# Another place in time for the scores and the maxima of a self attention pipeline

## The chip, the cores and the metric

The kernel runs on one core of a Trainium2 chip. Time is device time in microseconds (us), of which lower is better. TensorE appears in the profile as PE (its weight loads as PEld), VectorE as DVE, ScalarE as ACT, GpSimd as POOL, SyncE as SP (SPq is the queue in which it issues transfers).

## The reference

Four layers, each a cross attention of x (4 batches, 512 tokens, 128 features, 16 heads of 8) to a short context and then a feed-forward part. The change touches only the self attention inside the last feed-forward part:

```
hn = _layernorm(x, ln1_g, ln1_b)
q = (hn @ wq + bq).reshape(b, s, NH, D).transpose(0, 2, 1, 3)     # k and v likewise
scores = jnp.einsum('bhqd,bhkd->bhqk', q, k) / jnp.sqrt(jnp.float32(D))
attn = jax.nn.softmax(scores, axis=-1)
o = jnp.einsum('bhqk,bhkd->bhqd', attn, v)
x = x + (o @ wo + bo)
hn2 = _layernorm(x, ln2_g, ln2_b).reshape(-1, h)
# then a mixture of 8 experts on hn2, one expert for each token
```

## The kernel before, in words

Self attention is done in 16 sets. Set s is batch s // 4 and four of its 16 heads (one in each 32 partitions). Each set goes through four parts, written as Python generators, one version for each engine:

- `first(s)`: the queries and keys of the four heads are picked out of the batch's projections by matmuls with 0/1 matrices: two pairs of full-array matmuls. ACT copies each result out of PSUM, into QS (part of QB) and KS (part of KB).
- `second(s)`: the raw products, queries by keys, from which only the maximum of each row is taken. Eight pieces; each is a pair of matmuls of 32 rows (line 177, PS<-KB,QB) into a pair of PSUM banks, and one TENSOR_REDUCE on DVE (line 1832) over both banks.
- `maxima(s)`: PE transposes the maxima (line 888), ACT copies them (line 1297), SP issues four small transfers (line 2142) that put them beside the queries in QS. They cancel the row's maximum inside the next product.
- `third(s)`: the scores proper, keys by queries, 16 matmuls of 32 rows (PS<-QB,KB), one for each exponential on ACT (line 1306). They use three PSUM banks in turn, 4 to 6, so a score waits for the exponential of three scores before. The first waits for the transfers of the maxima.
- `fourth(s)`: the values. Four pieces of eight 128x32 matmuls (PS<-PT,RB, PS<-CX,RB and so on, by where the exponentials lie), added up in bank 7; then ACT copies the result to OT (line 1314).

The order of the work is not left to the hardware: each engine's program is written once, in a fixed order. `order` runs 19 steps; step i takes `first(i)`, `second(i-1)`, `third(i-2)` with `maxima(i-2)`, and `fourth(i-3)`. `weave` merges them: each stream has a list of times (a fraction of the step) for its pieces, and the piece with the smallest time comes next, of equal times that of the stream named first. The same lists order every engine. Within an engine everything is in order, so a piece that waits holds up all behind it. Raw products, firsts and transposes share PSUM banks 0 to 3, given out in turn; whoever takes one waits until its last reader is done.

Three steps also hold `self_norms` (layer norm on DVE and POOL, transpose on PE at line 837, three projections, for the next batch), three of the others `tail4` (division and output projection), three `route3` (routing), one `place3`. Steps without these are called plain here: five of them run from one transpose of maxima to the next, beginning at 868.09, 886.08, 903.21, 987.87 and 1080.35 us (the third and the fourth end with the first layer norm work of the step behind them).

Of the kernel before, what the change touches and what calls it, by code (L numbers as in the profile page):

```python
# [144 lines left out]
def by_turns(*streams):  # L145
    live = list(streams)
    while live:
        for s in list(live):
            try:
                next(s)  # L150
                yield
            except StopIteration:
                live.remove(s)


def idle(n):
# [8 lines left out]
def program(nc, A, out):  # L165
    with ExitStack() as ctx:
# [2131 lines left out]
        def order(norm, ahead, front, back, tail, prepare, route, capacity, l2_prepare, self_norms, first, second, maxima, third, fourth, tail4,  # L2298
# [52 lines left out]
            for i in range(19):  # L2351
                b, g = i // 4, i % 4
                streams = []
                if i < 16:
                    streams.append((first(i), [0.03, 0.09]))
                if 1 <= i <= 16:
                    streams.append((second(i - 1), [0.01 + 0.122 * n for n in range(8)]))
                if 2 <= i <= 17:
                    streams.append((maxima(i - 2), [0.07]))
                    streams.append((third(i - 2), [0.25 + 0.046 * n for n in range(16)]))  # L2360
                if i >= 3:
                    streams.append((fourth(i - 3), [0.0, 0.06, 0.12, 0.18, 0.5]))
                if i == 0:
                    streams.append((tail(23), 36))
                if i >= 7 and g == 3:
                    streams.append((tail4((i - 7) // 4), [0.1, 0.16, 0.22, 0.28, 0.43, 0.57, 0.7]))
                if g == 2 and b < 3:
                    streams.append((self_norms(b + 1), [0.02, 0.1, 0.12, 0.2, 0.22, 0.3, 0.32, 0.4, 0.55, 0.56, 0.67, 0.75, 0.83]))
                if i in (8, 12, 16):
                    streams.append((route3((i - 8) // 4), [0.02, 0.1, 0.12, 0.2, 0.32, 0.33, 0.45, 0.46, 0.49, 0.51, 0.53, 0.56, 0.59,  # L2370
                                                           0.62, 0.78, 0.79, 0.8, 0.92, 0.95]))
                if i == 14:
                    streams.append((place3(0), 20))
                weave(*streams)
# [6 lines left out]

            weave((experts3(0), 60), (last_route(), 75))
            weave((experts3(1), 60), (by_turns(gather3(0), gather3(1)), 12, 0.4))
            weave((by_turns(gather3(2), gather3(3)), 1))

# [115 lines left out]
```

## Time and profile before

| | |
|---|---|
| median of 3 runs | 1297.91 us (1297.84 to 1298.52) |
| the profiled execution | 1297.73 us, of which 1295.8 us are its span |
| mean granted clock of TensorE | 0.814 of full |
| PE busy | 1070.6 us (83%) |
| DVE busy | 636.6 us (49%) |
| ACT busy | 436.5 us (34%) |
| self attention, first to last transpose of maxima | 839.56 to 1161.72 us |
| the last chain, share by engine | PE 69%, DVE 16%, ACT 5%, issue 4%, DMA 2% |

How to read it: the span is from the first instruction to the last; the rest of the profiled time lies around it. The clock is what was granted to TensorE: 1.00 is 2.4 GHz, 0.50 is 1.2 GHz, and a value between is a mix in time. The start of a matmul and the start of the next tell what it cost; the busy time of a matmul contains its way through the array and overlaps the next. A row of a timeline is: start, length, engine, line, operation, what is written and read, shapes, count, and in brackets the idle time before and what ended it. A row of windows is: from and to, length, then for PE, PEld, DVE, ACT and POOL the busy time and the number of instructions, the clock, the transfers' share and GB/s. A row of the chain is start, length, what.

### The profile page before, as it was taken

What the parts mean: (1) busy time and instruction counts of PE and PEld (TensorE: products, weight loads), DVE (VectorE), ACT (ScalarE), POOL (GpSimd) and SP (SyncE); (2) the same over time, 40 slices, a digit from 0 to 9 for tenths busy, and PEclk for the clock granted to TensorE, in tenths of its full rate; (3) what the DMA queues carried; (4) which work ended last, traced back from release to release, by engine and by line L of the source; (5) the groups of instructions that cost most, each with busy time, mean ns of one, the idle gap of its engine ahead of it and who ended that gap; (6) DMA issues with size and microseconds to landing.
All of it is one profiled execution on the core that took longest, in us unless ns stands there. A gap on an engine that the chain in (4) does not pass through costs nothing.

```text
span 1295.8 us, 14774 instructions
## 1 busy us (share of the span) xinstructions
PE 1070.6 (83%) x5560; PEld 570.4 (44%) x5560; DVE 636.6 (49%) x1651; ACT 436.5 (34%) x842; POOL 139.9 (11%) x136
## 2 busy tenths in 40 slices
PE   4788999999986873874988887789899889888983
PEld 2344566665633432662753333333333333334753
DVE  5345656554644543227433434555665564653532
ACT  2333433232242230112222222245645454544431
POOL 1000000000001112015211001000100100200222
PEclk7689999999987765897796888766686676867987
DMA  9500000000030000111010000000000000001122
GB/s 296 163 1 1 1 1 1 1 1 1 21 110 1 8 6 24 47 55 27 2 39 1 1 1 1 0 1 1 1 1 1 1 1 1 17 2 31 41 62 71
DMA packets 31358, 33.71 MB, mean 26 GB/s; under 512 B 4053, under 2 KB 22893, under 8 KB 31160
## 3 DMA queue, kind: packets, MB, share of 16 engines
q1 hardware_dynamic: 29240, 28.99, 7.2%
q0 software_dynamic: 2048, 3.79, 1.0%
q8 instruction: 44, 0.72, 0.2%
q14 instruction: 26, 0.21, 0.1%
HBM read 23.31 MB, written 9.70 MB: 25 GB/s over the span
## 4 chain that ended last, share of the span: by engine, by line
PE 69%; DVE 16%; ACT 5%; issue 4%; DMA 2%; POOL 2%; SPq 1%; POOLq 0%; DVEq 0%; ACTq 0%
PE PS L177 63%; DVE KB L1501 3%; DVE KB L1832 3%; PE PS L611 3%; DVE Ht L1403 1%; POOL OT L2039 1%; DVE OT L1542 1%; ACT CX L1306 1%; PE PS L1010 1%; SPq L2142 1%; DMA QB<-KB 1%; DVE st L1390 1%; DVE CX L1542 1%; PE PS L619 1%; POOL ve L2022 1%
## 5 line engine op out<-in xcount | busy, mean ns | idle before, releaser
L1832 DVE TENSOR_REDUCE KB<-PS 128x2 fp32r<-128x1024 f32 x128 | 154.4, 1223 | 108.1 <-PE PS L177 107.8
L1182 ACT ACTIVATE PT<-PS 77x512 f32<-77x512 f32 x192 | 98.0, 590 | 162.4 <-PE PS L177 162.4
L177 PE MATMUL PS<-CX 32*77 32x512 f32 (+2 forms) x896 | 135.6, 616 | 18.2 <-DVE OT L1542 7.6
L177 PE MATMUL PS<-QB,KB 32*128 32x512 f32 x256 | 118.1, 628 | 16.7 <-DMA QB<-KB 10.0
L177 PE MATMUL PS<-HT,RA 128*128 128x512 f32 x288 | 131.5, 599 | 0.0
L2022 POOL TENSOR_TENSOR ve<-ve,nh 128x4 f32<-128x4 f32 x40 | 41.4, 1035 | 685.6 <-DVE ve L1398 685.6
L1501 DVE TENSOR_REDUCE KB<-PS 128x16 fp32r<-128x1232 f32 x48 | 69.1, 1440 | 76.1 <-PE PS L177 75.8
L177 PEld LDWEIGHTS PS<-RA,PT 128*128 128x128 f32 x816 | 98.6, 193 | 16.0 <-issue 16.0
L177 PE MATMUL PS<-RA,PT 128*128 128x128 f32 (+1 forms) x816 | 102.7, 277 | 1.4 <-DVE PT L1951 1.1
L177 PE MATMUL PS<-KB,QB 32*128 32x512 f32 x256 | 82.8, 623 | 15.5 <-DVE KB L1832 4.4
L1216 ACT ACTIVATE PT<-PS 128x512 f32<-128x512 f32 x72 | 42.9, 597 | 127.7 <-PE PS L177 127.7
L177 PEld LDWEIGHTS PS<-QB,KB 32*128 32x128 f32 x256 | 51.2, 234 | 75.5 <-ACT PT L1306 20.4
L177 PEld LDWEIGHTS PS<-CX 32*128 32x128 f32 (+1 forms) x896 | 50.3, 204 | 68.0 <-issue 23.5
L1669 DVE TENSOR_TENSOR PT<-PT,PS 128x512 f32<-128x512 f32 x72 | 49.5, 687 | 57.0 <-PE PS L177 48.0
L177 PEld LDWEIGHTS PS<-HT,RA 128*128 128x128 f32 x288 | 52.4, 193 | 54.0 <-issue 52.9
L1306 ACT ACTIVATE PT<-PS 128x512 f32<-128x512 f32 x112 | 60.0, 614 | 27.8 <-PE PS L177 27.5
L177 PE MATMUL PS<-PT,VB 77*32 77x512 f32 x384 | 56.5, 664 | 6.8 <-ACT CX L1130 3.0
L177 PEld LDWEIGHTS PS<-KB,QB 32*128 32x128 f32 x256 | 30.9, 231 | 65.1 <-issue 26.0
L177 PE MATMUL PS<-PT,RB 128*32 128x512 f32 x224 | 56.5, 843 | 0.0
L177 PE MATMUL PS<-KB 32*77 32x512 f32 x192 | 56.5, 1024 | 0.0
L177 PE MATMUL PS<-HT,S 128*128 128x512 f32 x56 | 43.9, 885 | 15.1 <-DVE KB L1501 10.8
L1306 ACT ACTIVATE CX<-PS 128x512 f32<-128x512 f32 x78 | 42.1, 607 | 28.5 <-PE PS L177 28.2
(260 smaller groups left out, 1563.7 us busy)
## 6 DMA issues: line engine op xcount, KB each, us to landing
RA<-in_l_w SPq DMA_DIRECT2D x1, 2304.0 KB, 10.9
RB<-in_l_w SPq DMA_DIRECT2D x1, 2048.0 KB, 15.0
RA<-in_l_w SPq DMA_DIRECT2D x1, 2048.0 KB, 8.6
d<-OT SPq DMA_DIRECT2D x2, 960.0 KB, 9.2
RB<-d SPq DMA_DIRECT2D x6, 256.0 KB, 3.0
o<-PT SPq DMA_DIRECT2D x6, 256.0 KB, 2.3
dbuf<-OT SPq DMA_DIRECT2D x2, 640.0 KB, 5.3
X<-in_x SPq DMA_DIRECT2D x4, 256.0 KB, 4.4
```

The costliest lines, as they stand in the source:

```text
L177: return e.matmul(o, l, r, start=first, stop=last, skip_group_check=True)
L611: m = e.transpose(PS[:, k, 128 * hg:128 * hg + 128], outputs_at(key, hg)[:, 128 * j:128 * j + 128], ident[:, :])
L619: m = e.transpose(PS[:, k, 128 * j:128 * j + 128], ON[:, 256 * j + 128 * c:256 * j + 128 * c + 128], ident[:, :])
L1010: m = e.transpose(PS[:, k, 128 * c:128 * c + 128], slot[i % 3][:, 128 * c:128 * c + 128], ident[:, :])
L1182: e.activation(slot[s][0:NK, :], PS[0:NK, 4 + j, :], ACT.Exp, bias=0.0, scale=a.scale).then_inc(*expd(i, r, j))
L1216: e.activation(slot[s], PS[:, banks.of(silu, i, x, c), :], ACT.Silu).then_inc(*silu(i, x, c))
L1306: e.activation(exps[p], PS[:, banks.of(expd, "s", s, c, j), :], ACT.Exp, bias=0.0, scale=a4.scale).then_inc(*expd("s", s, c, j))
L1501: e.tensor_reduce(o, PS[:, 0:4, 0:308].rearrange("p i (r k) -> p i r k", k=NK), AX, ALU.max).then_inc(*rmax(i, t))
L1542: e.tensor_copy(outputs_at((i,), r), PS[:, 0, :]).then_inc(*otc(i, r))
L1669: e.tensor_tensor(P, P, PS[:, banks.of(glu, i, x, c), :], ALU.mult).then_inc(*glu(i, x, c))
L1832: e.tensor_reduce(o, PS[:, k:k + 2, :], AX, ALU.max).then_inc(*rmax("s", s, t, p2))
L2022: e.tensor_tensor(ve[:, 8 * par + 4:8 * par + 8], ve[:, 8 * par:8 * par + 4], nh[:, :], ALU.pow).then_inc(*rstd(*key))
```

## The change

The four parts stay as they are; only the times in `order` change, and with them the order of the instructions on PE, DVE and ACT. The programs of SP and POOL have the same instructions in the same order. `part` is new: it takes n pieces of a generator and leaves the rest for later. Now `maxima(i-1)` stands at the end of step i, behind the raw products of the same set, and not early in the step after. `third` of a set is spread over two steps: 12 scores from 0.28 to 0.97 of one step, the last four from 0.03 to 0.22 of the next. `fourth` begins at 0.26, behind them. `first` goes from the beginning of the step to 0.55 and 0.67, and the last five pieces of `self_norms` move back by 0.1 to 0.13.

```diff
+def part(g, n):
+
+    for _ in range(n):
+        try:
+            next(g)
+        except StopIteration:
+            return
+        yield
...
                 if i < 16:
-                    streams.append((first(i), [0.03, 0.09]))
+                    streams.append((first(i), [0.55, 0.67]))
                 if 1 <= i <= 16:
-                    streams.append((second(i - 1), [0.01 + 0.122 * n for n in range(8)]))
+                    streams.append((maxima(i - 1), [0.97]))
+                    streams.append((second(i - 1), [0.01 + 0.118 * n for n in range(8)]))
+                if i >= 3:
+                    streams.append((part(scores, 5), [0.03 + 0.0625 * n for n in range(5)]))
+                    streams.append((fourth(i - 3), [0.26, 0.32, 0.38, 0.44, 0.62]))
                 if 2 <= i <= 17:
-                    streams.append((maxima(i - 2), [0.07]))
-                    streams.append((third(i - 2), [0.25 + 0.046 * n for n in range(16)]))
-                if i >= 3:
-                    streams.append((fourth(i - 3), [0.0, 0.06, 0.12, 0.18, 0.5]))
+                    scores = third(i - 2)
+                    streams.append((part(scores, 12), [0.28 + 0.0625 * n for n in range(12)]))
...
                 if g == 2 and b < 3:
-                    streams.append((self_norms(b + 1), [0.02, 0.1, 0.12, 0.2, 0.22, 0.3, 0.32, 0.4, 0.55, 0.56, 0.67, 0.75, 0.83]))
+                    streams.append((self_norms(b + 1), [0.02, 0.1, 0.12, 0.2, 0.22, 0.3, 0.32, 0.4, 0.66, 0.67, 0.8, 0.88, 0.95]))
```

Every line number of the changed kernel is 10 higher. The first place is PE around the transpose of the maxima in a plain step. Before, with what each instruction waits for (rmax is a reduce, mq the transfers of the maxima, qact and kact the copies of the firsts, mts the copy of the maxima, expd an exponential):

```order
L888 MATMUL PS<-ident,KB 16x128
L177 MATMUL PS<-KB,RR 128x512 [waits rmax]
L177 MATMUL PS<-KB,RR 128x512
L177 MATMUL PS<-PT,RB 32x512 x4
L177 MATMUL PS<-KB,QB 128x512 [waits kact]
L177 MATMUL PS<-KB,QB 128x512
L177 MATMUL PS<-PT,RB 32x512 [waits expd]
L177 MATMUL PS<-PT,RB 32x512
L177 MATMUL PS<-MT,RB 32x512
L177 MATMUL PS<-mkb,RB 32x512
L177 MATMUL PS<-QB,KB 128x512 [waits mq1]
L177 MATMUL PS<-KB,QB 128x512 [waits qact,mts]
```

Between the transpose and the first score of its set stood a first, two pieces of values and a raw pair. The same place after the change:

```order
L187 MATMUL PS<-QB,KB 128x512 [waits expd]
L187 MATMUL PS<-KB,QB 128x512 [waits rmax]
L187 MATMUL PS<-KB,QB 128x512
L187 MATMUL PS<-QB,KB 128x512 [waits expd] x3
L898 MATMUL PS<-ident,KB 16x128 [waits rmax]
L187 MATMUL PS<-KB,QB 128x512 [waits mts]
L187 MATMUL PS<-KB,QB 128x512
L187 MATMUL PS<-QB,KB 128x512 [waits expd] x2
L187 MATMUL PS<-KB,QB 128x512 x2
L187 MATMUL PS<-QB,KB 128x512 [waits expd] x2
L187 MATMUL PS<-KB,QB 128x512 [waits rmax]
L187 MATMUL PS<-KB,QB 128x512
```

The transpose now stands three scores behind the last raw pair and waits for its reduce; the raw pair behind it waits for ACT's copy of the maxima, and the third raw pair for the reduce of the first. Three raw pairs and four scores of the set before stand behind it, and then the values. The second place is PE in the values of a plain step. Before:

```order
L177 MATMUL PS<-CX,RB 32x512 [waits ots]
L177 MATMUL PS<-CX,RB 32x512 x3
L177 MATMUL PS<-KB,QB 128x512 [waits rmax]
L177 MATMUL PS<-KB,QB 128x512
L177 MATMUL PS<-QB,RR 128x512 [waits rmax]
L177 MATMUL PS<-QB,RR 128x512
L177 MATMUL PS<-CX,RB 32x512 x2
L177 MATMUL PS<-PT,RB 32x512 x2
L888 MATMUL PS<-ident,KB 16x128
```

Values and firsts stood side by side, with one raw pair and the transpose between them and no score. After:

```order
L187 MATMUL PS<-CX,RB 32x512 [waits ots]
L187 MATMUL PS<-CX,RB 32x512 x3
L187 MATMUL PS<-QB,KB 128x512 [waits expd,mq1]
L187 MATMUL PS<-CX,RB 32x512 x2
L187 MATMUL PS<-PT,RB 32x512 x2
L187 MATMUL PS<-QB,KB 128x512
L187 MATMUL PS<-KB,QB 128x512 [waits rmax]
L187 MATMUL PS<-KB,QB 128x512
L187 MATMUL PS<-PT,RB 32x512 x4
L187 MATMUL PS<-QB,KB 128x512
L187 MATMUL PS<-PT,RB 32x512 x2
```

A score stands behind every piece of values. The two firsts follow later, each between a score, a raw pair and a score (third place):

```order
L187 MATMUL PS<-QB,KB 128x512 [waits expd]
L187 MATMUL PS<-QB,RR 128x512 [waits rmax]
L187 MATMUL PS<-QB,RR 128x512
L187 MATMUL PS<-QB,KB 128x512 [waits expd]
L187 MATMUL PS<-KB,QB 128x512 [waits qact]
L187 MATMUL PS<-KB,QB 128x512
L187 MATMUL PS<-QB,KB 128x512 [waits expd]
L187 MATMUL PS<-KB,RR 128x512 [waits rmax]
L187 MATMUL PS<-KB,RR 128x512
```

Of 16 scores in a plain step, seven now stand in this stretch of values and firsts and nine around the transpose.

## Rows read from the trace of the kernel before

**Rows 1.** Windows by step: length, busy us (instructions) by engine, clock, DMA

```profile
868.09:886.08 17.99, 16.52 (x73) 5.91 (x70) 9.69 (x8) 10.00 (x20) 0.00 (x0) 0.68 0.01 2
886.08:903.21 17.13, 16.29 (x73) 5.80 (x69) 9.57 (x8) 10.00 (x20) 0.00 (x0) 0.73 0.00 0
903.21:920.26 17.05, 15.58 (x73) 6.17 (x69) 10.28 (x12) 10.00 (x20) 0.00 (x0) 0.70 0.01 1
920.26:943.57 23.31, 18.85 (x89) 8.08 (x86) 15.94 (x37) 12.28 (x23) 3.29 (x3) 0.78 0.00 1
...
987.87:1006.18 18.31, 17.55 (x74) 5.74 (x70) 10.89 (x17) 10.00 (x20) 0.13 (x1) 0.69 0.00 0
1006.18:1034.79 28.61, 24.24 (x90) 8.83 (x87) 15.27 (x31) 12.61 (x23) 3.15 (x3) 0.62 0.00 1
...
1080.35:1099.03 18.68, 17.91 (x75) 6.37 (x71) 10.14 (x11) 10.00 (x20) 0.00 (x0) 0.68 0.00 0
...
sum 322.16, PE 287.11 PEld 116.00 DVE 190.95 ACT 163.27 POOL 24.69; mean PE 19.14 PEld 7.73 DVE 12.73 ACT 10.88 POOL 1.65
```

**Rows 2.** Timeline of PE, 882.3 to 886.1 us, low clock

```profile
882.34 0.79 PE L177 MATMUL PS<-KB,QB 32*128 32x512 f32 x2
883.06 1.22 PE L177 MATMUL PS<-QB,RR 128*128 128x512 f32 x2
884.21 1.94 PE L177 MATMUL PS<-PT,RB 128*32 128x512 f32 x8
886.08 0.38 PE L888 MATMUL PS<-ident,KB 128*16 128x128 f32 x1
```

**Rows 3.** Timeline of PE, 903.2 to 907.4 us, high clock, and the wait

```profile
903.25 0.71 PE L177 MATMUL PS<-KB,RR 128*128 128x512 f32 x2
903.89 1.07 PE L177 MATMUL PS<-PT,RB 128*32 128x512 f32 x8
904.89 0.50 PE L177 MATMUL PS<-KB,QB 32*128 32x512 f32 x2
905.32 0.62 PE L177 MATMUL PS<-PT,RB 128*32 128x512 f32 x2
...
907.33 0.50 PE L177 MATMUL PS<-QB,KB 32*128 32x512 f32 x1 [0.94 <-DMA QB<-KB]
```

**Rows 4.** Timeline of PE: a raw pair with two scores

```profile
861.45 0.79 PE L177 MATMUL PS<-KB,QB 32*128 32x512 f32 x2 [0.84 <-DVE KB L1818]
...
862.59 1.06 PE L177 MATMUL PS<-PT,RB 128*32 128x512 f32 x1
```

**Rows 5.** Timeline of ACT in the stretch of scores

```profile
894.18 4.11 ACT L1306 ACTIVATE PT<-PS 128x512 f32<-128x512 f32 x8
```

**Rows 6.** Timeline of DVE: the maxima of two raw pairs

```profile
905.43 1.23 DVE L1832 TENSOR_REDUCE KB<-PS 128x2 fp32r<-128x1024 f32 x1 [2.86 <-PE PS L177]
908.10 2.36 DVE L1832 TENSOR_REDUCE KB<-PS 128x2 fp32r<-128x1024 f32 x2 [1.45 <-PE PS L177]
```

**Rows 7.** Chain that ended last, 903.5 to 907.3 us

```profile
903.53 0.28 ACT KB L1297
...
905.67 1.61 DMA QB<-KB
```

**Rows 8.** Waits from 839.56 to 1161.72 us: total, times, longest

```profile
PEld PS L177 <- DMA QB<-KB: 17.4, 11, 2.2
PE PS L177 <- DMA QB<-KB: 8.0, 8, 1.7
PE PS L837 <- DVE Ht L1403: 5.8, 3, 2.3
```

**Rows 9.** Windows between changes of clock, columns as in rows 1

```profile
880.48:888.39 7.91, 7.91 (x32) 1.90 (x31) 1.61 (x2) 2.25 (x5) 0.00 (x0) 0.50 0.01 2
...
902.05:908.87 6.82, 5.53 (x38) 1.56 (x37) 2.52 (x3) 2.56 (x6) 0.00 (x0) 1.00 0.01 1
...
898.57:902.05 3.48, 3.48 (x13) 0.99 (x12) 1.10 (x2) 0.71 (x2) 0.00 (x0) 0.50 0.00 0
```

## The prediction, as it was put on record

> **What bounds the kernel now.** I read the windows from one transpose of maxima to the next first [rows 1], since the change lies between 839.56 and 1161.72 us and nowhere else: 15 such steps, 322.16 us in sum. The five plain ones take 17.99, 17.13, 17.05, 18.31 and 18.68 us, mean 17.83, with PE at work for 15.6 to 17.9 us of each, DVE for about 10 and ACT for 10.00. So PE bounds them. Their clock is only 0.68 to 0.73. Two of the three steps with `self_norms` stand there too, 23.31 and 28.61 us, at 0.78 and 0.62.
>
> The second view is PE's timeline at both levels of the clock, where the start of the next matmul gives the price. At 1.2 GHz [rows 2] a raw pair costs 0.72 us (882.34 to 883.06), a first 1.15 (to 884.21), a piece of values 1.87 (to 886.08). At 2.4 GHz [rows 3] a first costs 0.64, values 1.00, a raw pair 0.43. A raw pair with two scores costs 1.14 at the low level (861.45 to 862.59) [rows 4]; for the high one I take the sum of a pair and half as much again, 0.65.
>
> The third view is ACT [rows 5]: eight exponentials in a row begin at 894.18 and last 4.11 us, some 0.50 each. While scores stand together (16 of them, and a copy, 8.3 us by this) PE goes at ACT's pace, and it is all the same whether its clock is high or low. Outside that stretch a step has four pieces of values, two firsts and three raw pairs, 6.6 us at the high level and 11.9 at the low.
>
> The fourth view is the transfer of the maxima. From the transpose (903.21, the end of the second window in rows 1) to the end of the transfers (905.67 + 1.61) 4.07 us go by [rows 7], and PE waits at the first score [rows 3]: 0.94 us there, 8.0 us in eight cases on the matmuls and 17.4 us in eleven on their weight loads (the same waits partly, so not to be added) [rows 8].
>
> The fifth is the clock [rows 9]. It was low while values and firsts ran without a pause from 880.48 to 888.39 and from 898.57 to 902.05, and rose behind these 7.9 and 3.5 us; the high stretch from 902.05 lasted 6.82 us and ended in the scores. So PE's being busy is not what raises it here.
>
> **The change, part by part.** No instruction is added or removed. What I work out is the length of a plain step after the change, in two parts.
>
> Around the transpose stand nine scores and five raw pairs, from the end of the second first to the first piece of values. ACT needs 9 x 0.50 = 4.5 us. The chain of DVE is longer. The raw pair behind the first waits for ACT's copy of that first: 903.89 to 904.89, 1.00 us [rows 3]. Its reduce starts 0.54 us after the pair (905.43), and two reduces in a row take 2.36 us [rows 6]: 3.90 us. Now the transpose, which waits for the second of them, and behind it a raw pair that waits for ACT's copy of the maxima: 903.21 to 903.53 + 0.28, 0.60 us with 0.05 to get there [rows 7]: 4.55. The third raw pair of the new set needs the first one's bank: 0.54 + 1.23 for that reduce, then the pair itself 0.43: 6.8 us, and 7.1 at the low level. I take 6.9. Here the DVE takes over from ACT as what is late, and this part depends little on the clock.
>
> The stretch of values and firsts holds, in order: values, score, values, score with raw pair, values, score, values, then score-pair-score, first, score-pair-score, first. A score by itself has no row between two full-array pieces; its bounds are nothing (under a neighbour, as in rows 4, where two scores add 0.42) and a whole raw pair, 0.43 or 0.72. I take the whole, since full-array work on both sides leaves it no neighbour. High: 4 x 1.00 + 3 x 0.43 + 2 x 0.65 + 2 x 0.64 = 7.9 us. Low: 4 x 1.87 + 3 x 0.72 + 2 x 1.14 + 2 x 1.15 = 14.2 us. The raw pair behind the first of the two firsts waits for its copy on ACT, 0.3 us more than the score in between covers at the high level.
>
> The Trainium skill, page "TensorE: Matmul & The Clock Gate", section "Part 3: Packing small matmuls", says that matmuls of 32 rows in different row groups run at once, while a lone one takes as long as one of 128 rows. By it the three lone scores, which ran under raw pairs at ACT's pace before, now cost their full price; the rows of a pair agree (0.72 for one pair, 1.14 with two scores more). Without it the step would be 1.3 to 2.2 us shorter than what follows. It speaks against the change.
>
> So a plain step is 6.9 + 7.9 + 0.3 = 15.1 us at the high level throughout and 7.1 + 14.2 = 21.3 at the low. Which share is low? If the clock rises as long after the first values as before, on the mean of 7.9 and 3.5, at 5.7 us, the stretch is 5.7 + (1 - 5.7 / 14.2) x 7.9 = 10.4 us, and the high level need last only 4.7 us more, less than the 6.82 seen. The step is 6.9 + 10.4 + 0.3 = 17.6 us, against 17.83: -0.2 us. Over 15 steps (the ten with extra work have the same frame) that is -3 us. What is gained is mostly paid back: the wait for the maxima is nearly gone (from the transpose to the first score of its set there are now 0.65, some 2.3 and a piece of values, 3.9 us at the high level and 4.8 at the low, against the 4.07 needed), and ACT's pace no longer sets 8 us of a step, but the low clock now falls on work that PE's clock decides.
>
> In the three steps with `self_norms` the transpose at line 837 waited 5.8 us in three times for the norm on DVE [rows 8]. It stood 0.15 of a step behind that norm and now stands 0.26 behind, which is 2 us more or better: I take -5 us, bounds 0 and -5.8. Its four transposes and the projections now stand beside the firsts, in the part of the step that I expect at the high level; in the two such steps shown they ran at 0.78 and 0.62. These steps are 5.5 to 10.8 us longer than a plain one; a tenth of three times that, -2 us, bounds -8 and +3. `tail4`, `route3` and `place3` keep their times, and I leave them at nothing; they depend on DVE, which is at work for 190.95 of the 322.16 us [rows 1], and on their neighbours, so +-3.
>
> The sum against the profiled execution: 1297.73 - 3 - 5 - 2 = 1287.7 us. The median of the runs is 0.2 above that execution: 1288 us.
>
> **The rivals.** *The clock rises later.* Each piece of values has a score behind it now, and the firsts are cut off from the values; if what raises the clock is full-array work standing close, it comes late or never. The place is the stretch of values in each step. If it rises only behind all four pieces, at 9.6 us, the stretch is 9.6 + 2.6 = 12.2 and the step 19.4 us, +1.6: +24, less 5 for the norms' wait, 1317 us; in half of the steps 1305. With no rise at all the step is 21.3 us and the kernel 1345. A plain step is as long as before when the rise comes at 6.1 us, and with the gain of the norms the kernel is slower only from 7 us on. For it: the step of 880.48 needed 7.9 us of values and firsts with no score in between. Against it: that of 898.57 needed 3.5. As one figure, 1308 us.
>
> *The clock stays high.* Scores alone, where PE idles at ACT's pace, are what ended the high stretches; they are never alone in the middle of a step now. Then a plain step is 15.1 us: 15 x -2.7 = -41, -7 for the norms, 1250 us. Against it: 6.9 us of each step still hold only 32-row work at DVE's pace, as long as the high stretch from 902.05 lasted in all. The same page of the Trainium skill, section "Why this matters for your kernels", advises to keep TensorE busy without a break for the full clock; by that this case would be the likely one. The trace does not agree: PE was busy for all of 7.91 us from 880.48 at 0.50.
>
> *Nothing is gained.* The new waits (the raw pair for the copy of the maxima, the transpose for the reduce, pairs for the copies of the firsts) come to just what the transfers cost, and the norm finds another thing to wait for, such as its bank: 1298 us. For it: the raw pair at 861.45 waited 0.84 us for a reader of its bank [rows 4], and still would. Against it: two separate gains must be cancelled.
>
> **How the numbers follow.** Forecast 0.45, the clock rises later 0.27, stays high 0.13, nothing gained 0.15. About 0.2% (2.6 us) is what a measurement tells from no change. Faster: 0.43 of the forecast's, all of the high clock's, and 0.02 of the last: 0.58. Same: 0.02 and 0.11: 0.13. Slower: 0.27 and 0.02: 0.29. The forecast's own range is 1280 to 1296, a clock that rises 1 us earlier or later (0.44 us in each of 15 steps, 7 us). The range for 8 in 10 reaches down a part of the way to the high clock and up over half of the late one: 1263 to 1312.
>
> **What would show it.** Right: between the second first and the first values 6.5 to 7.5 us, the transpose waiting there for the reduce; no wait of a score for the transfers over 0.5 us; the transpose at line 847 without a wait; plain steps of 16.5 to 18.5 us that have the clock rise among the values. Wrong: plain steps over 19 us at a clock near 0.55, or near 15 us at over 0.9; raw pairs that wait over 1 us for the copies of the firsts; a lone score that costs nothing.

## The result, and the profile after

The changed kernel takes 1324.32 us (median of four runs, 1318.76 to 1332.28), the kernel before in the same session 1297.88 (1291.48 to 1298.52): a ratio of 1.022, interval 1.016 to 1.028. It is slower by 2.2%, clear of the noise (whether by more than 2% is not). The forecast was 1288, and the time lies above the range as well (1263 to 1312). All numbers on a kernel's steps below come from one profiled execution of it, here one of 1325.54 us.

First the windows from one transpose of maxima to the next, as in [rows 1]: the five plain steps, the two steps with `self_norms`, one with `route3`, and the sum of all 15.

```profile
860.20:880.18 19.98, 17.12 (x71) 5.41 (x70) 10.18 (x9) 11.31 (x22) 0.00 (x0) 0.70 0.00 1
880.18:902.98 22.80, 20.59 (x69) 6.44 (x70) 9.52 (x8) 10.85 (x20) 0.00 (x0) 0.50 0.00 1
902.98:922.03 19.05, 16.30 (x69) 5.09 (x70) 9.52 (x8) 10.42 (x20) 0.00 (x0) 0.68 0.00 0
922.03:942.77 20.74, 18.55 (x85) 6.79 (x85) 15.83 (x39) 11.60 (x22) 3.31 (x3) 0.82 0.01 2
...
967.40:996.83 29.43, 28.20 (x97) 12.43 (x98) 13.86 (x32) 11.88 (x21) 1.02 (x1) 0.50 0.00 1
996.83:1019.22 22.39, 21.14 (x70) 6.96 (x70) 10.21 (x9) 11.33 (x21) 0.00 (x0) 0.50 0.00 1
1019.22:1040.74 21.52, 19.32 (x86) 6.92 (x86) 15.83 (x39) 11.59 (x22) 3.29 (x3) 0.78 0.01 2
...
1089.20:1111.59 22.39, 21.14 (x71) 6.96 (x71) 10.21 (x9) 11.33 (x21) 0.00 (x0) 0.50 0.00 1
...
sum 345.44, PE 303.05 PEld 116.80 DVE 191.30 ACT 166.97 POOL 24.73; mean PE 20.20 PEld 7.79 DVE 12.75 ACT 11.13 POOL 1.65
```

The 15 steps take 345.44 us against 322.16, 23.3 more of the 27.9 by which the spans differ (1323.7 against 1295.8). The same matmuls keep PE busy for 303.05 us instead of 287.11, 15.9 us more, and PE's idle time grows by 7.3 (42.4 against 35.1); as much as that is added in the three steps with `tail4` alone (11.7 against 4.3). By kind of step: the five plain ones 106.6 us against 89.2 (+17.5), the seven with `tail4`, `route3` or `place3` 173.5 against 152.6 (+20.9), the three with `self_norms` 65.4 against 80.5 (-15.1). In three of the five plain steps the third number from the right is 0.50: PE's clock is at 1.2 GHz from end to end.

Such a step in the timeline of PE (start, duration, operation), from its first piece of values:

```profile
1000.05 1.94 PE L187 MATMUL PS<-PT,RB 128*32 128x512 f32 x8
1001.92 0.79 PE L187 MATMUL PS<-QB,KB 32*128 32x512 f32 x1
1002.64 1.07 PE L187 MATMUL PS<-PT,RB 128*32 128x512 f32 x3
...
1007.10 0.79 PE L187 MATMUL PS<-QB,KB 32*128 32x512 f32 x1
1007.82 1.94 PE L187 MATMUL PS<-CX,RB 128*32 128x512 f32 x8
1009.68 0.79 PE L187 MATMUL PS<-QB,KB 32*128 32x512 f32 x1
...
1011.98 0.79 PE L187 MATMUL PS<-QB,KB 32*128 32x512 f32 x1
1012.74 0.80 PE L187 MATMUL PS<-KB,QB 32*128 32x512 f32 x2
...
1013.88 1.22 PE L187 MATMUL PS<-KN,RR 128*128 128x512 f32 x2
1015.04 0.79 PE L187 MATMUL PS<-QB,KB 32*128 32x512 f32 x1
```

PE has no gap of note here: 15.0 us from the first values (1000.05) to the end of the firsts (1015.04), all at the low level, where 14.2 and 0.3 were worked out. What is over lies in one place: the second score-pair-score takes 1.90 us (1011.98 to 1013.88) in place of 1.14, since its raw pair starts only when the score ahead of it is through. A score by itself costs what a raw pair does, 0.72 us (1001.92 to 1002.64). That is the price I took. The prices were right; the level of the clock was not.

In the step of 902.98 the clock did rise. The same view there:

```profile
906.62 1.94 PE L187 MATMUL PS<-CX,RB 128*32 128x512 f32 x8
...
911.80 1.46 PE L187 MATMUL PS<-PT,RB 128*32 128x512 f32 x8
913.18 0.50 PE L187 MATMUL PS<-QB,KB 32*128 32x512 f32 x1
913.61 0.62 PE L187 MATMUL PS<-PT,RB 128*32 128x512 f32 x2
...
918.14 0.50 PE L187 MATMUL PS<-QB,KB 32*128 32x512 f32 x1
...
922.03 0.37 PE L898 MATMUL PS<-ident,KB 128*16 128x128 f32 x1 [0.73 <-DVE KB L1842]
```

The piece at 911.80 takes 1.38 us, between 1.87 and 1.00, so the rise falls in it, 5.2 to 6.6 us behind the first values, where 5.7 was forecast (windows of 1 us have 0.50 up to 912, 0.68 in the next and then 1.00, which puts it at 6.0). Even so the step takes 19.05 us, not 17.6: 11.5 us from the first values to the end of the firsts (10.7 forecast) and 7.5 around the transposes (3.9 from 918.14 to 922.03, 3.6 from 902.98 to 906.62; 6.9 forecast).

The step of 860.20, the fifth plain one, began at the high level, lost it behind a wait for the transfers, and got it back 8.7 us behind its first values (862.96), in the fourth piece (6.3 behind the second, 865.35, the first one to run at the low level):

```profile
862.96 1.07 PE L187 MATMUL PS<-PT,RB 128*32 128x512 f32 x8
864.72 0.69 PE L187 MATMUL PS<-QB,KB 32*128 32x512 f32 x1 [0.69 <-DMA QB<-KB]
865.35 1.94 PE L187 MATMUL PS<-PT,RB 128*32 128x512 f32 x8
...
871.38 0.75 PE L187 MATMUL PS<-CX,RB 128*32 128x512 f32 x3
```

The waits of PE from 837.1 to 1182.5 us (total, times, longest), which answer to [rows 8]:

```profile
PE PS L898 <- DVE KB L1842: 11.3, 10, 2.5
...
PE PS L187 <- ACT KB L1298: 3.4, 4, 1.0
PE PS L187 <- ACT KB L1307: 3.2, 9, 0.4
...
PE PS L187 <- DMA QB<-KB: 1.4, 2, 0.7
```

The waits of matmuls for the maxima's transfers fell from 8.0 us to 1.4, and that of `self_norms` at line 847 is gone, as forecast; only the limit of 0.5 us for a single one was passed, in two waits of 0.7. A new one has come: the transpose (line 898) for its reduce, 11.3 us in ten.

### The profile page after: what moved, and what is told of

Read it like the earlier page. It is cut to its first block, busy times and chain, and to the rows that moved or that the text cites. A ratio compares the mean times of both kernels' runs of the same rounds, so it can differ in the third digit from the quotient of the medians.

```text
span 1323.7 us, 14801 instructions
## 1 busy us (share of the span) xinstructions
PE 1086.0 (82%) x5560; PEld 569.1 (43%) x5560; DVE 636.3 (48%) x1651; ACT 443.4 (33%) x842; POOL 139.6 (11%) x136
## 4 chain that ended last, share of the span: by engine, by line
PE 72%; DVE 15%; ACT 5%; issue 4%; POOL 2%; DMA 1%; SPq 0%; POOLq 0%; DVEq 0%; ACTq 0%
PE PS L187 65%; DVE KB L1511 3%; DVE KB L1842 3%; PE PS L621 3%; PE PS L1020 1%; DVE OT L1552 1%; DVE Ht L1413 1%; ACT KB L1298 1%; DVE st L1400 1%; POOL OT L2049 1%; POOL ve L2032 1%; PE PS L629 1%; DVE CX L1552 1%; PE PS L531 1%; ACT CX L1316 1%
## 5 line engine op out<-in xcount | busy, mean ns | idle before, releaser
L187 PE MATMUL PS<-CX 32*77 32x512 f32 (+2 forms) x896 | 128.1, 582 | 18.9 <-DVE OT L1552 7.8
L187 PE MATMUL PS<-QB,KB 32*128 32x512 f32 x256 | 126.5, 612 | 11.9 <-ACT PT L1316 4.5
L187 PE MATMUL PS<-KB,QB 32*128 32x512 f32 x256 | 72.5, 677 | 23.2 <-DVE KB L1842 6.4
L1226 ACT ACTIVATE PT<-PS 128x512 f32<-128x512 f32 x72 | 42.9, 597 | 127.7 <-PE PS L187 127.7
L1316 ACT ACTIVATE PT<-PS 128x512 f32<-128x512 f32 x112 | 62.7, 601 | 67.0 <-PE PS L187 64.2
L187 PE MATMUL PS<-PT,RB 128*32 128x512 f32 x224 | 60.0, 870 | 0.0
L187 PE MATMUL PS<-HT,S 128*128 128x512 f32 x56 | 42.7, 863 | 15.1 <-DVE KB L1511 10.9
L187 PE MATMUL PS<-KB 32*77 32x512 f32 x192 | 53.7, 968 | 0.0
L187 PE MATMUL PS<-RB,PT 128*128 128x128 f32 (+2 forms) x352 | 49.8, 303 | 4.2 <-DVE PT L1536 3.3
## 6 DMA issues: line engine op xcount, KB each, us to landing
RA<-in_l_w SPq DMA_DIRECT2D x1, 2304.0 KB, 10.7
```

Of the source, the lines that this page charges most:

```text
L187: return e.matmul(o, l, r, start=first, stop=last, skip_group_check=True)
L1226: e.activation(slot[s], PS[:, banks.of(silu, i, x, c), :], ACT.Silu).then_inc(*silu(i, x, c))
L1316: e.activation(exps[p], PS[:, banks.of(expd, "s", s, c, j), :], ACT.Exp, bias=0.0, scale=a4.scale).then_inc(*expd("s", s, c, j))
```

## The experiments

Fifteen kernels ran. Each has its ratio to the kernel before, from runs on the same chip, with a 95% interval. All medians of before lie between 1294.8 and 1298.3 us, single runs of it between 1281 and 1308; a single profile is read with that in mind. e1 to e4, e5 to e8, e9 to e12 and e13 to e15 ran on four chips; between these groups the ratios are the surer comparison.

| kernel | us | ratio | plain step, mean of 5 | 3 steps with norms | 7 others |
|---|---|---|---|---|---|
| before | 1298 | 1 | 17.8 | 80.5 | 152.6 |
| after | 1324.3 | 1.022 | 21.3 | 65.4 | 173.5 |
| e1: before, maxima early | 1317.1 | 1.015 | 18.5 | 84.2 | 163.5 |
| e5: after, maxima late (steps of its longest execution) | 1322.9 | 1.023 | 19.3 | 80.6 | 177.8 |
| e3: after, values and firsts in a row | 1313.2 | 1.012 | 17.2 | 76.2 | 173.8 |
| e8: e3, maxima late | 1301.7 | 1.006 | 15.5 | 72.7 | 159.9 |
| e13: after, values in a row | 1304.4 | 1.006 | 18.0 | 67.4 | 165.2 |
| e12: e13, maxima late | 1284.8 | 0.990 | 17.1 | 67.5 | 151.1 |
| e15: e5, values in pairs | 1283.1 | 0.987 | 15.9 | 66.3 | 155.6 |
| e14: e12, tail4 behind the values | 1273.9 | 0.983 | 16.7 | 69.6 | 145.8 |

"Late" is 0.07 of the step after, as before the change; "early" is 0.97, right behind the raw products.

**e1, the maxima alone.**

```diff
 (kernel before)
-streams.append((maxima(i - 2), [0.07]))
+streams.append((maxima(i - 1), [0.97]))   # ahead of second(i - 1)
```

> The kernel before with one part of the change alone: the maxima are transposed at 0.97 of the step of their raw products, everything else is where it was. The wait for the transfers (1.0 to 1.6 us in eleven of the steps) goes. Theory 1 (that wait is on the path and nothing takes its place): 1282 to 1287 us. Theory 2 (the clock or the new wait of the transpose for the reduce gives it back): 1294 to 1301 us.

Measured 1317.14 us, ratio 1.015 (1.009 to 1.022). The early transpose takes the wait for the transfers away completely and costs all the same, most of it (10.9 us) in the seven steps with extra work. PE waits 8.8 us in twelve cases for the reduce ahead of the transpose. By itself this looks like a cause. e5 says how far.

**e2, the new times of self_norms alone.**

```diff
 (kernel before)
-... 0.4, 0.55, 0.56, 0.67, 0.75, 0.83]
+... 0.4, 0.66, 0.67, 0.8, 0.88, 0.95]
```

> The kernel before with the new times of self_norms alone (the last five pieces 0.1 to 0.13 of a step later). Theory 1 (only the wait of the transpose for the norm goes, 5.8 us in three steps): 1291 to 1294 us. Theory 2 (the extra full-array work also comes at a better clock: in the changed kernel the three steps together are 65.4 us instead of 80.5): 1280 to 1288 us. Theory 3 (the chain of projections is now late for the firsts at 0.03 and 0.09 of the next step, which the change moved and this kernel doesn't): 1298 to 1306 us, with a wait of PE for the projections' split halves of 2 us or more.

Measured 1299.16 us, ratio 1.003 (0.999 to 1.006): no change. The norm steps were 75.9 us instead of 80.5 in its profile, the plain ones 18.2 instead of 17.8, and the seven others 158.3 instead of 152.6.

**e3, values and firsts in a row.**

```diff
 (changed kernel)
-(first(i), [0.55, 0.67])
+(first(i), [0.263, 0.265])
-(fourth(i - 3), [0.26, 0.32, 0.38, 0.44, 0.62])
+(fourth(i - 3), [0.26, 0.262, 0.264, 0.266, 0.62])
```

> The changed kernel, but the four pieces of values and the two firsts stand together in each step (values, values, first, values, first, values), with no score and no raw pair between them; the scores stay spread over the rest of the step and the maxima stay behind their raw products. Theory 1 (the clock: full-array work that is cut up by scores doesn't raise it, and then each values piece costs 1.87 instead of 1.00 us): the clock rises 3.5 to 5 us into the stretch, plain steps fall from 21.3 us (mean of five) to 17 to 18.5, the kernel to 1265 to 1285 us, and the granted clock of plain steps to 0.65 or more. Theory 2 (structure: the lone scores and the new waits cost what they cost at whichever clock): only three lone scores of 0.43 to 0.72 us and the waits behind the firsts go, 1.5 to 3 us a step, 1280 to 1302 us, with plain steps still at a clock of 0.50 in three of five cases.

Measured 1313.23 us, ratio 1.012 (1.006 to 1.019). The plain steps went to 17.2 us at a clock of 0.70, all five alike, from 21.3; the seven others did not move (173.8), and the three with `self_norms` lost again what they had gained (76.2). So the clock explains the plain steps, and something more holds the others.

**e4 and e6, each piece of values twice,** in the changed kernel and in the one before.

```diff
-for j in range(4):
-    m = mm(e, PS[...], vv[...], exps[...], c == 0, c == 3)
+for twice in range(2):
+    for j in range(4):
+        m = mm(e, PS[...], vv[...], exps[...], c == 0 and twice == 0, c == 3 and twice == 1)
```

> The changed kernel with each of the four pieces of values of a set done twice in a row (the sums and their divisors are both doubled, so the quotient is the same). It adds 64 pieces of 1.00 us at the high or 1.87 us at the low level. Theory 1 (the clock): the doubled full-array work raises the clock in every step, early in the stretch, so that plain steps take 21 to 23 us at a clock of 0.7 or more, about what they take now, and the kernel 1315 to 1350 us: work is added and little or no time. Theory 2 (structure, the clock is what it is): +64 to +120 us, 1388 to 1444, and steps at 0.50 as often as now.

> The kernel before with each of the 64 pieces of values computed twice (the second time into the same sums, so the normalised result is the same): the same doubling as in e4, where it was done to the changed kernel and cost 33 us for 64 pieces (0.5 us each, half the cheapest price of a piece seen, 1.00 us). If it was cheap there because the clock was low and the extra work raised it, and the clock of the kernel before has less to give back, it costs 45 to 64 us here: 1343 to 1362. If a doubled piece is cheap wherever it stands (the second hidden in a wait that both kernels have), it costs the same 33 here: 1331.

e4: 1357.37 us, ratio 1.044 (1.036 to 1.053), 33 us over the changed kernel for 64 pieces, 0.52 us each (29 us by the two ratios). e6: 1346.80 us, 1.041 (1.032 to 1.049), 49.6 over the kernel before, 0.78 each. In a row of two a piece costs 0.89 us at the high level (885.38 to 886.27 in e15), 57 us for 64, so the extra work cost less than its price, clearly in the changed kernel, where nearly half of it came back. Its plain steps grew by 0.4 us only (21.7), with four pieces more in each. Two of them, the windows of e4:

```profile
864.83:886.24 21.41, 19.78 (x103) 6.83 (x102) 10.27 (x9) 11.08 (x22) 0.00 (x0) 0.74 0.01 2
1009.86:1032.06 22.20, 20.11 (x103) 6.88 (x102) 10.21 (x9) 10.90 (x21) 0.00 (x0) 0.73 0.01 1
```

103 matmul records instead of 70, less PE time than the 21.14 of the step above, and the clock at 0.74 and 0.73 instead of 0.50. PE was not short of time in the changed kernel, but of the clock. (A doubled piece is also two in a row; see e15.)

**e5, the changed kernel with the maxima late.**

```diff
 (changed kernel)
-streams.append((maxima(i - 1), [0.97]))
+streams.append((maxima(i - 2), [0.07]))   # ahead of the scores of i - 2
```

> The changed kernel (scores spread, values and firsts in their new places, new times of self_norms), but with the maxima of a set transposed where they were before, at 0.07 of the step after, instead of right behind their raw products at 0.97. Theory of the clock (scores between the pieces of values keep PE's clock low, wherever the maxima stand): the plain steps stay at 19 to 22 us at a clock of 0.5 to 0.7, the kernel at 1312 to 1328 us. Theory of the maxima (the transpose that waits for its reduce, and what follows behind it, is what costs, as e1 with 1317 suggests): plain steps of 17.5 to 18.5 us, the seven steps with tail4, route3 or place3 at 150 to 160 us in sum instead of 173.5, the kernel at 1290 to 1305.

Measured 1322.93 us, ratio 1.023 (1.015 to 1.030), the same as the changed kernel. The early maxima are not what makes the changed kernel slow: moving them back alone gives nothing. Elsewhere they do cost: 19 us in e1, and 19.6 between e12 and e13 (21 by the ratios). The 11.5 us between e8 and e3 are 8 by the ratios, 0.6% with an uncertainty of 0.8, and so not certain. The profiled execution of e5 was the longest of five (1339.4 us, at a clock of 0.787 where the others had 0.799 to 0.807, the changed kernel 0.803 to 0.807), so no argument rests on its row of the table.

**e7, the kernel before with maxima, values and firsts first of all.**

```diff
 (kernel before)
-(first(i), [0.03, 0.09])
+(first(i), [0.005, 0.006])
-(maxima(i - 2), [0.07])
+(maxima(i - 2), [0.0])
-(fourth(i - 3), [0.0, 0.06, 0.12, 0.18, 0.5])
+(fourth(i - 3), [0.001, 0.002, 0.003, 0.004, 0.5])
```

> The kernel before, with only the order at the start of a step changed: the transpose of the maxima stands first (0.0 instead of 0.07), behind it the four pieces of values in a row, behind these the two firsts in a row, and only then the raw products and scores as before. Theory of the clock: full-array work without 32-row work in between raises the clock sooner, and the transfers of the maxima (4.07 us) run beside the values (4 x 1.00 + 2 x 0.64 = 5.3 us or more), so that the waits for them (8.0 and 17.4 us in the kernel before) are gone and none comes for the reduce, which has 2.4 us of the step's end: plain steps of 16.5 to 17.2 us instead of 17.83, the kernel at 1280 to 1290. Rival: the reduce is late for a transpose at 0.0, and PE waits 0.5 to 1.5 us for it in each step: 1297 to 1310, as in e1.

Measured 1343.18 us, ratio 1.039 (1.033 to 1.045). Both theories were far off. Its waits say why:

```profile
PE PS L177 <- DVE KB L1832: 27.0, 24, 1.9
PE PS L888 <- DVE KB L1832: 10.7, 13, 1.7
```

Raw products that are held back behind the values then come closer together, and wait for the reduces on DVE that free their banks: 27 us, where the kernel before has 2.3 in three. I had counted the transpose's wait and not theirs.

**e10, the kernel before with values and firsts in a row,** the maxima left at 0.07.

```diff
 (kernel before)
-(first(i), [0.03, 0.09])
+(first(i), [0.007, 0.008])
-(fourth(i - 3), [0.0, 0.06, 0.12, 0.18, 0.5])
+(fourth(i - 3), [0.0, 0.002, 0.004, 0.006, 0.5])
```

> The kernel before, with nothing spread: only its values stand in a row at the step's start (0.0 to 0.006) and its firsts right behind them (0.007, 0.008), with the raw products and the transpose of the maxima (0.07) after these. It is to say whether the grouping alone gives what e8's plain steps gained (15.5 us against 17.8). Theory of the clock alone: the clock rises sooner here too, plain steps of 16 to 17 us, the kernel at 1280 to 1292. Rival (the spreading has a part of its own, since 16 scores in a row go at ACT's pace, 8.3 us a step, whatever the clock): plain steps stay at 17.3 to 18 us, the kernel at 1295 to 1310, the worse since raw products held back come to DVE in a crowd, as in e7.

Measured 1339.17 us, ratio 1.030 (1.026 to 1.034), worse than either. The start of a step in its timeline of PE:

```profile
868.12 0.28 PE L888 MATMUL PS<-ident,KB 128*16 128x128 f32 x1
868.84 0.50 PE L177 MATMUL PS<-KB,QB 32*128 32x512 f32 x2 [0.45 <-ACT KB L1297]
872.23 0.79 PE L177 MATMUL PS<-QB,KB 32*128 32x512 f32 x1 [2.89 <-DMA QB<-KB]
```

And from its waits of PE, over the 15 steps:

```profile
PE PS L177 <- DMA QB<-KB: 38.6, 15, 3.9
```

The values no longer stand between the transpose and the first score. Transfers that had cost 8.0 us now cost 38.6, and the high level, won in the row of values, is spent in that wait: the raw pair at 868.84 takes 0.50, the matmuls at 872.23 take 0.79 (windows of 1 us have 1.00 up to 871, 0.55 in the next). Here the row of values gains nothing unless other work covers the transfers; with the scores spread (e8) no matmul waits for them any more.

**e8, scores spread, values and firsts in a row, maxima late.** It is e5 with the edit of e3.

> e5 and e3 together: scores spread over the step, maxima at 0.07 of the step after, and the four pieces of values and the two firsts in a row at 0.26, with no score between them. Theory of the clock: plain steps of 17.2 us or less as in e3, the kernel at 1290 to 1303 if the maxima's place was the rest of e3's loss (1313), at 1310 to 1316 if it was not. Theory of the maxima: the seven steps with extra work fall from e3's 173.8 us to 150 to 160 us; if it is something else in the spreading (more places where PE waits for ACT's and DVE's work), they stay at 165 to 175.

Measured 1301.74 us, ratio 1.006 (1.001 to 1.010): 21 us less than e5 by the grouping, 11.5 less than e3 by the maxima. The plain steps take 15.5 us, the shortest of all. The seven others are still longer than before. In one with `tail4`, PE's timeline has at 1.2 GHz what stands ahead of the values, and at 2.4 what stands behind them:

```profile
935.33 1.11 PE L621 MATMUL PS<-ident,OT 128*128 128x128 f32 x4
...
937.52 1.11 PE L621 MATMUL PS<-ident,OT 128*128 128x128 f32 x4
...
939.29 1.12 PE L621 MATMUL PS<-ident,OT 128*128 128x128 f32 x4
...
947.90 0.66 PE L621 MATMUL PS<-ident,OT 128*128 128x128 f32 x4
```

**e9, e8 with tail4 behind the values.**

```diff
 (e8)
-(tail4(...), [0.1, 0.16, 0.22, 0.28, 0.43, 0.57, 0.7])
+(tail4(...), [0.267, 0.269, 0.3, 0.36, 0.46, 0.58, 0.72])
```

> e8 with tail4 moved: its sixteen full-array transposes (four groups) stood 0.10 to 0.28 of the step, between raw products and ahead of the values, where the trace of e8 has them at the low clock (935.33, 937.52, 939.29: 1.05 us for each group of four against 0.59 at 947.90). Now they come right behind the values and firsts, at 0.267 to 0.36, where the clock is high. Theory of the clock: each of the three steps with tail4 (24.0, 21.3 and 25.9 us in e8) is 1.4 us shorter for its three groups and about as much for what stands around them, some 8 us in all: from 1302 to 1290 to 1296 us. Rival: these steps are long since DVE's reciprocals, reduces and the sum at the step's end are late; later transposes make them later still: 1302 to 1310.

Measured 1284.84 us, ratio 0.990 (0.986 to 0.993): 17 us less than e8 and faster than the kernel before. The 17 are twice the forecast of 8. In the profiles the three steps with `tail4` went from 71.2 us to 61.1 (24.0, 21.3, 25.9 to 21.5, 19.7, 20.0), most of it in the third, whose clock went from 0.63 to 0.84; the later transposes made nothing late.

**e11, the matmuls of self_norms closer together.**

```diff
 (e9)
-... 0.4, 0.66, 0.67, 0.8, 0.88, 0.95]
+... 0.4, 0.64, 0.65, 0.69, 0.73, 0.75]
```

> e9 with the matmuls of self_norms closer together: transposes at 0.64, the projection of the values at 0.69, the other two at 0.73 and 0.75 (0.66, 0.80, 0.88 and 0.95 in e8 and e9), so that full-array work of 7 us at the low level stands nearly in a row. In the trace of e8 all of it ran at the low clock (4 projections from 924.05 to 931.51, 2.0 us each two or eight matmuls). Theory of the clock: it rises within them, 1 to 2 us less in each of three steps, 3 to 6 us less than e9. Rival: they wait for one another's copies on ACT and DVE (0.8 us each), nothing gained or 1 to 3 us lost against e9.

Measured 1284.97 us, ratio 0.989 (0.985 to 0.992), the same as e9. The gain expected did not come; the norm steps are 3.1 us shorter in its profile (72.6 against 75.7), and the seven others 2.2 longer.

**e12, e5 with only the values in a row** (the second edit of e3).

> e5 (scores spread, maxima at 0.07; 1323 us) with the four pieces of values in a row, but the firsts left at 0.55 and 0.67, apart from each other and from the values. e8, with the firsts behind the values, took 1302. If what counts is how much full-array work stands in a row (four pieces alone: 4.0 us at the high level, 7.5 at the low), it comes out in between, 1306 to 1316 us, with plain steps of 16.5 to 18.5 us. If only the scores between the pieces held the clock down, it comes out at e8's 1302; if six in a row are needed, at 1320 to 1325.

Measured 1284.78 us, ratio 0.990 (0.986 to 0.993): 38 us less than e5 by one line, and 17 less than e8 (43 and 21 by the ratios). All the guesses erred on the high side: the firsts need not stand with the values. With the firsts there the plain steps are shorter (15.5 against 17.1) but the others longer, and matmuls wait 8.7 us in eleven for the reduces in e8 and 1.9 in three in e12. I take it that the raw products behind the moved firsts come in a crowd, as in e7; no run isolates it.

**e13, the changed kernel with only the values in a row.**

> The changed kernel with one line different: the four pieces of values stand in a row (0.26, 0.262, 0.264, 0.266 instead of 0.26, 0.32, 0.38, 0.44). Maxima stay right behind their raw products (0.97), firsts at 0.55 and 0.67. If the scores and raw products between the pieces are the cause of the loss, most of the 26 us over the kernel before is gone: between e12's 1285 and 11 us more for the maxima's place (e3 against e8), 1285 to 1298. If the early transpose of the maxima or the norms' new times are a cause of their own, it stays above 1305.

Measured 1304.40 us, ratio 1.006 (1.002 to 1.010). This is the changed kernel with one line different: 20 of its 26 us are gone. One of its plain steps as a window:

```profile
986.56:1004.29 17.73, 15.36 (x70) 5.87 (x70) 10.14 (x9) 10.58 (x21) 0.00 (x0) 0.69 0.00 1
```

All five have 0.68 or 0.69. Over the 15 steps PE is busy for 277.3 us instead of 303.05 and idle for 45.3 instead of 42.4: the whole gain is busy time of PE, at a higher clock. What remains over the kernel before, 0.6%, is less than what the maxima's place costs (19.6 us against e12), and its waits show that place as e1's did:

```profile
PE PS L898 <- DVE KB L1842: 9.4, 10, 2.5
```

Of the 18.9 us by which its 15 steps are longer than e12's, 12.7 are idle time of PE (45.3 against 32.6) and 6.1 busy time.

**e14, e12 with tail4 behind the values** (the edit of e9).

> e12 (1285 us) with tail4's four groups of transposes right behind the values, as in e9. In e8 this brought 17 us; but in e12 two of the three steps with tail4 ran at 0.92 and 1.00 already (19.5 and 19.2 us), only the third at 0.71 (24.7 us). Theory of the clock: only the third has something to give, 0 to 5 us: 1280 to 1285. Rival, a gain of its own for tail4's place, whatever the clock: 1268 to 1278.

Measured 1273.91 us, ratio 0.983 (0.978 to 0.987), the fastest kernel here: 1.7% below the one before. The gain over e12 is 10.9 us where the clock's theory gave 0 to 5. In the profiles the third `tail4` step gives 4.3 of it (24.7 to 20.4), the other two nothing together (38.7 to 38.8). Of the 10.4 us between the two spans, 5.6 lie ahead of the first transpose of maxima (838.77 against 833.19), where the two programs are the same; so about half of what the profiles show is not this edit's. All six runs lie below all six of e12, but on another chip: by the ratios the gain is 9 us, and its size is not settled. The place is the same as in e9; PE's timeline:

```profile
1093.05 2.78 PE L187 MATMUL PS<-PT,RB 128*32 128x512 f32 x10
...
1097.96 1.09 PE L621 MATMUL PS<-ident,OT 128*128 128x128 f32 x8
```

Eight transposes now take 1.0 us, as much as four did at 935.33 in e8.

**e15, e5 with the values in two pairs.**

```diff
 (e5)
-(fourth(i - 3), [0.26, 0.32, 0.38, 0.44, 0.62])
+(fourth(i - 3), [0.26, 0.262, 0.44, 0.442, 0.62])
```

> e5 (1323 us) with the pieces of values in two pairs (0.26, 0.262 and 0.44, 0.442) in place of single ones; e12 has all four in a row and takes 1285. A pair is 3.7 us at the low level, a row of four 7.5. If the clock rises by how much full-array work stands in a row, and 4.5 us of it are needed (the row of four in e12 rose 4.5 us in, at 904.5), pairs do little: 1310 to 1322. If every score taken from between two pieces gives its share, two of the three gaps are closed: 1293 to 1303.

Measured 1283.06 us, ratio 0.987 (0.981 to 0.992): 40 us less than e5, as good as the row of four. That refutes my guess that a row of 4.5 us is needed. A plain step of it as a window:

```profile
894.60:909.80 15.20, 14.10 (x70) 5.30 (x70) 9.53 (x9) 10.29 (x20) 0.00 (x0) 0.72 0.00 1
```

The values of the step before it (from 880.66) and its own (from 896.65), in PE's timeline:

```profile
884.23 0.79 PE L187 MATMUL PS<-QB,KB 32*128 32x512 f32 x2
...
885.38 0.63 PE L187 MATMUL PS<-PT,RB 128*32 128x512 f32 x3
...
886.27 0.60 PE L187 MATMUL PS<-mkb,RB 128*32 128x512 f32 x2
...
896.65 2.62 PE L187 MATMUL PS<-CX,RB 128*32 128x512 f32 x10
...
899.10 0.60 PE L187 MATMUL PS<-CX,RB 128*32 128x512 f32 x2
```

The second piece of the first pair ends at the high level already (0.60 at 899.10, against 1.07 at the low), 2.5 us behind the first values. In the step before, its first values at 880.66, the scores at 884.23 still take 0.79 and the next values 0.63, so the rise came over 3.5 us in, and three scores and a raw pair between the two pairs did not prevent it.

## Why the prediction was wrong

**The step that failed** is the low clock's share: "If the clock rises as long after the first values as before, on the mean of 7.9 and 3.5, at 5.7 us". I took the rise as something that comes a fixed time after the first values, and read that time from two stretches without a score in them [rows 9]. The changed kernel puts a score, with or without a raw pair, between any two pieces. There the rise came at its time in one plain step (6.0 us), late in another (8.7), and not at all in three of five. The 10.4 and 0.3 us for values and firsts were 15.0 in the one shown. It is shown by e13 (the values in a row give back 20 us, all of it busy time of PE, with 0.69 in every plain step), by e12 against e5 (38 us), and by e4 (64 pieces more for half their price, the clock up from 0.50 to 0.74). The rival that I named *the clock rises later* is what happened. It had 0.27, and its price of 1317 if the rise came behind all four pieces was 7 us short. That it came so near is in part luck: it had 1.6 us more for each of the 15 steps and 5 less for the norms, where the plain steps lost 17.5, the seven others 20.9, and the norm steps gained 15.1. I had written the very condition ("if what raises the clock is full-array work standing close") and judged it by one stretch for and one against, neither of which had scores in it: rows that could not decide. Which property of the sequence the clock answers to is not shown; in e15 scores between two pairs of values did not prevent the rise.

**Steps with extra work.** "`tail4`, `route3` and `place3` keep their times, and I leave them at nothing", within 3 us: they lost 20.9 us, 11.8 of it in the three with `tail4` and 8.8 in those with `route3`. With `route3` it is mostly one step that stayed at 0.50 (29.4 us against 23.2). With `tail4`, 7.4 of the 11.8 are idle time of PE: in each of the three it now waits 1.15 us for the reduce ahead of the transpose at the step's end, 1.0 for ACT's copy of a first and 0.5 for an exponential. The rest is busy time, nearly all of it in the third (22.2 us against 18.3, at a clock of 0.70 against 0.84). The full-array transposes of `tail4` had stood among values at the high level (0.66 for a group of four at 947.68 before); with the values moved from 0.0 to 0.26 of the step, some come at the low level ahead of the rise: two groups of four in the first step (1.12 at 947.70), one in the second, all in the third. This was a moved neighbour, not a moved instruction, and I did not ask which side of the rise it would be on. What that place is worth was run in e8 only, where e9 moves the transposes back and gains 17 us, 10 of them in the `tail4` steps of the profiles.

**Around the transposes.** 6.9 us forecast, 7.5 measured in the step of 902.98. The sequence is right (the transpose waits for the second of two reduces, 3.9 us behind the firsts, as worked out). At the low level it was 7.4 (22.39 less 15.0) where 7.1 was worked out.

**Scores by themselves.** Priced as a whole raw pair; 0.72 us low and 0.43 high (913.18 to 913.61), as taken. But I counted their price and not what they do to the clock. (That a lone matmul of 32 rows takes as long as one of 128 stands in the section "Why this matters for your kernels" of the page "TensorE: Matmul & The Clock Gate" of the Trainium skill, and not in its Part 3.)

**What was right.** The waits for transfers nearly gone, line 847 without a wait, and the norm steps shorter, by 15.1 us where 7 were said. Alone (e2) the new times brought nothing that can be measured; so of the 15 us, the norms' times are not shown to be the cause. In the changed kernel two of these steps ran at 0.82 and 0.78, with their projections in the high part.

**The maxima's place.** I booked it as a gain. It is none: late is better by 20 us with the values in a row (e12 against e13, and two thirds of it are idle time of PE, above all the transposes' wait for the reduce, 9.4 us in e13), and perhaps by 11 with the firsts beside them (e8 against e3). The parts of the change do not add up like terms of a sum: with the values spread, the place is worth 1.4 us, which is nothing that can be told from noise; with them in a row, 20.

The page "TensorE: Matmul & The Clock Gate" of the Trainium skill advises, in "Why this matters for your kernels", to keep TensorE busy without a break for the full clock. This case's trace does not agree: PE worked without a gap of note from 1000.05 to 1015.04 at 0.50, so being busy was not enough to raise the clock. That a pause can lose it does agree: e10 lost its high level within a wait of 2.9 us.

## What to carry to other kernels

Before small matmuls are spread evenly, mark in the trace where the clock rises in each step and what stands on either side of it; in this kernel full-array work kept in rows of two or more was worth more than even spacing, and the small matmuls belong where they cover a transfer or another engine's pace. A forecast of when the clock rises is worth only as much as its rows resemble the new sequence; where none does, one cheap run with the disputed instructions in a row, or with the full-array work doubled, decides it. One move's value depends on the others, so try the pieces of a change crosswise: the spreading was good and its places for the values bad.

## What the runs showed of the hardware

- With a score between every two pieces of values (and a raw pair in one of the three gaps), PE was busy for 21.14 of 22.39 us and was granted 0.50 of its clock throughout, in two steps; with two pieces side by side (e15) all five plain steps had 0.70 to 0.72.
- Work added can cost little more than half its price: 64 pieces of 0.89 us each (57 us) cost 33 us in e4, and 50 in e6.
- The time from the first values to the rise is not fixed even in one kernel: 2.5 us at most in one step of e15, over 3.5 in the step before, 6.0 and 8.7 in two of the changed kernel.
- Runs of one kernel differ by 1.5% on one chip (e13: 1293.8 to 1312.8 in twelve) and by 2% over four (before: 1280.8 to 1307.9), more than many of the differences looked for; a single profile of it is one draw of these.
